# x tiles through DRAM from the sixth on, spread gate products, and zero rows written in step 14

## The diff under test

x goes through DRAM from tile 5 on instead of tile 11; attention tile 21 is turned on TensorE, so 21 tiles in place of 22 go through DRAM. The gate products stand in four portions, two in step 11 and two in step 12, the sums over columns at the end of step 12, and their reading moves to step 13. The zero rows and the table's first values are written in step 14 instead of step 6.

```diff
-        X_QUADS = 11
-        A_QUADS = 22
+        X_QUADS = 5
+        A_QUADS = 21
...
+        GATE_STEPS = (GATES + 2, GATES + 3)
...
-                if t == 6:
+                if t == 14:
                     store_pads()
...
-                if t == GATES + 2:
+                if t == GATE_STEPS[-1] + 1:
                     act.wait_ge(wog_full, 1)
...
-                if t == GATES + 2:
+                if t == GATE_STEPS[-1] + 1:
                     dve.wait_ge(wog_hi, 1)
...
-            def gate_products():
+            def gate_products(c):
 
                 pe.wait_ge(wot_read, KC)
+                for k in range(KC):
+                    mm_(bank[6][:, E * c:E * (c + 1)], wot[:, c, P * k:P * (k + 1)], gw[:, k, 0:E], start=(k == 0),
+                        stop=(k == KC - 1))
+
+            def gate_columns():
+
                 pe.wait_ge(gwb_done, 1)
-                for c in range(KC):
-                    for k in range(KC):
-                        mm_(bank[6][:, E * c:E * (c + 1)], wot[:, c, P * k:P * (k + 1)], gw[:, k, 0:E], start=(k == 0),
-                            stop=(k == KC - 1))
                 for k in range(KC):
                     ins = mm_(bank[6][:, KC * E:KC * E + 2 * E], ones[:], gw[:, k, :], start=(k == 0), stop=(k == KC - 1))
                 ins.then_inc(wog_full, 1)
...
+                if t in GATE_STEPS:
+                    gate_products(2 * GATE_STEPS.index(t))
                 v = tile_at(t, TURN_X)
...
-                if t == GATES + 2:
-                    gate_products()
...
+                if t in GATE_STEPS:
+                    gate_products(2 * GATE_STEPS.index(t) + 1)
                 b = routed_at(t, COUNTS)
...
+                if t == GATE_STEPS[-1]:
+                    gate_columns()
                 for k in EARLY_TURN.get(t, ()):
```

## What the kernel has to compute

```python
def _L0_attn_ref(x, ...):                 # on layernorm(x), x is 4 x 1024 x 512, 16 heads
    q, k, v = (heads(x @ w.T + b) for w, b in ...)
    qp, kp = elu(q) + 1, elu(k) + 1
    kv = einsum('bhsd,bhse->bhde', kp, v)
    z = einsum('bhsd,bhd->bhs', qp, kp.sum(axis=2))[..., None]
    attn = einsum('bhsd,bhde->bhse', qp, kv) / (z + EPS)
    return attn @ o_w.T + o_b

def _L0_ffn_ref(x, ...):                  # on layernorm(x), 8 experts, capacity 1280 rows each
    gates = softmax(x_flat @ gating_w)
    topk_w, topk_idx = top_k(gates, 2)    # weights normalised over the two
    buf = rows of x_flat gathered by expert, until the capacity is full
    out_e = relu(buf @ w1 + b1) @ w2 + b2
    return sum over the two experts of out_e * weight

x = x + _L0_attn_ref(_layernorm(x), ...)
x = x + _L0_ffn_ref(_layernorm(x), ...)
```

## Baseline

| | |
|---|---|
| median of three runs | 1976.94 us |
| profiled execution, its own time / its span | 1976.51 / 1974.9 us |
| busy: TensorE, VectorE, ScalarE, GpSimd | 98%, 52%, 32%, 41% |
| chain that ended last: TensorE | 94% |
| TensorE granted clock, 92 to 94 / 94 to 96 / 400 to 410 / 410 to 420 us | 0.71 / 0.50 / 0.84 / 0.82 |
| TensorE busy, 390 to 400 / 400 to 410 / 410 to 420 us | 8.77 / 4.85 / 9.47 us |
| DMA share, 34 to 38 / 46 to 50 / 120 to 140 / 140 to 160 us | 0.92 / 1.05 / 0.37 / 0.64 |
| zero rows issued (step 6) | 43.53 and 44.01 us |
| step 14: x tile 13 sent / its return issued / VectorE turns it (step 15) | 125.47 / 127.90 / 134.08 us |
| step 15: attention sums start / query product starts on TensorE | 140.37 / 142.08 us |

### One profiled run, no edit

One profiled execution on the slowest core, in us unless ns is written; L12 is line 12 of the kernel. 1 busy time (PEld: TensorE's weight loads), 2 busy tenths in 40 slices (PEclk: granted clock), 3 DMA queues, 4 the chain that ended last, 5 costly groups with the idle time before them and its releaser, 6 DMA issues.

```text
span 1974.9 us, 29396 instructions
## 1 busy us (share of the span) xinstructions
PE 1939.5 (98%) x10110; PEld 1711.1 (87%) x10111; DVE 1025.6 (52%) x1843; ACT 631.2 (32%) x977; POOL 805.0 (41%) x972
## 2 busy tenths in 40 slices
PE   8999999989999999999999999999999999999996
PEld 7899999978889989898888888888888988988985
DVE  5367788858534554455443624454436346345442
ACT  4444443435312432243222412332224224223321
POOL 2122236276653463345335234153352461550641
PEclk9999999999999999999999999999999999999998
DMA  7245555457122532153205403332054044143221
GB/s 188 77 123 166 147 163 153 126 139 232 42 41 43 147 76 37 22 164 80 32 12 138 105 18 73 108 80 32 11 138 102 20 117 116 28 108 100 53 43 21
DMA packets 151666, 178.89 MB, mean 91 GB/s; under 512 B 38320, under 2 KB 93232, under 8 KB 151600
## 3 DMA queue, kind: packets, MB, share of 16 engines
q1 hardware_dynamic: 121232, 134.68, 22.6%
q0 software_dynamic: 30368, 43.35, 13.0%
HBM read 124.59 MB, written 53.37 MB: 90 GB/s over the span
## 4 chain that ended last, share of the span: by engine, by line
PE 94%; DVE 2%; DMA 1%; issue 1%; ACT 1%; POOL 1%; SPq 0%; DVEq 0%; POOLq 0%; ACTq 0%
PE bank L1639 18%; PE bank L1642 18%; PE bank L1643 18%; PE pair_v L1639 8%; PE pair_v L1642 8%; PE pair_v L1643 8%; PE pair_o L1643 5%; PE pair_o L1642 5%; PE pair_o L1639 5%; PE bank L1766 1%; PE pair_o L1860 1%; PE pair_v L1860 1%; PE bank L1649 0%; DMA stage<-L_attn_v_w_dram 0%; DMA at<-a_quads 0%
## 5 line engine op out<-in xcount | busy, mean ns | idle before, releaser
L1150 DVE CAST h_hi<-h 128x512 fp32r<-128x512 f32 x320 | 142.3, 445 | 759.2 <-ACT h L862 758.8
L690 POOL DMA_INDIRECT out_dram<-ys,tab_s x80 | 134.5, 1681 | 651.9 <-DVE ys L1143 632.4
L657 POOL DMA_INDIRECT xg<-normed,quad_rows x304 | 305.5, 1005 | 103.4 <-issue 86.9
L1642 PE MATMUL bank<-w_lo,h_hi 128*128 128x512 f32 x752 | 295.1, 392 | 0.0
L1643 PE MATMUL bank<-w_hi,h_lo 128*128 128x512 f32 x752 | 294.8, 392 | 0.0
L1639 PE MATMUL bank<-w_hi,h_hi 128*128 128x512 f32 x752 | 293.0, 390 | 0.1
L862 ACT ACTIVATE h<-bank,b_cur 128x512 f32<-128x512 f32 x160 | 110.2, 689 | 505.2 <-PE bank L1643 504.9
L862 ACT ACTIVATE h<-pair_v,b_cur 128x512 f32<-128x512 f32 x160 | 110.3, 689 | 493.6 <-PE pair_v L1643 493.6
L1639 PE MATMUL bank<-et_hi,w_hi 128*128 128x384 f32 (+1 forms) x640 | 229.1, 358 | 4.6 <-DVE et_lo L1132 2.3
L1152 DVE TENSOR_TENSOR h_lo<-h,h_hi 128x512 fp32r<-128x512 f32 x320 | 223.2, 697 | 11.0
L1643 PE MATMUL pair_v<-et_hi,w_lo 128*128 128x384 f32 (+1 forms) x640 | 227.7, 356 | 0.0
(11 more groups left out here) (277 smaller groups left out, 3726.4 us busy)
## 6 DMA issues: line engine op xcount, KB each, us to landing
w_raw<-L_ffn_w_dram SPq DMA_DIRECT2D x128, 512.0 KB, 4.0
xb<-_attn_hidden_states_dram SPq DMA_DIRECT2D x32, 256.0 KB, 3.3
xr<-_attn_hidden_states_dram SPq DMA_DIRECT2D x32, 256.0 KB, 3.5
out_dram<-x SPq DMA_DIRECT2D x32, 256.0 KB, 3.6
normed<-x1n SPq DMA_DIRECT2D x32, 256.0 KB, 3.8
a_quads<-at SPq DMA_DIRECT2D x22, 256.0 KB, 2.3
at<-a_quads SPq DMA_DIRECT2D x22, 256.0 KB, 2.6
x_quads<-xn SPq DMA_DIRECT2D x21, 256.0 KB, 2.5
```

What stands on the lines that cost most here:

```text
L657: nc.gpsimd.indirect_dma_start(out=xg[:, h, P * a:P * (a + 1)], out_offset=None, in_=normed_quads, in_offset=bass.IndirectOffsetOnAxis(ap= ...
L690: nc.gpsimd.indirect_dma_start(out=out, out_offset=bass.IndirectOffsetOnAxis(ap=tab_s[:, h, 0:1].bitcast(I32), axis=0), in_=ys[:, h, :], i ...
L1150: ve_.tensor_copy(h_hi[:, mm % 4, :], h32[:, mm % 2, :]).then_inc(h_split_hi, 1)
L1642: mm_(out_, lh, rl, start=False, stop=False, skip_group_check=shared)
```

## Timing with the edit

New time over old: 1.0021, so close to no change.

The changed kernel takes 1980.98 us (median of 30 runs, 1976.07 to 1985.27) against 1976.96 us before (30 runs, 1974.14 to 1979.04). The ratio is 1.0021, 95% interval 1.0016 to 1.0027: slower by 4 us. The profiled executions took 1981.06 us (span 1979.4 us) and 1976.51 us (span 1974.9 us).

What follows compares the result with a forecast made beforehand. TensorE, busy almost without a gap, was taken to bound the kernel where the change acts. 2.4 + 1.6 + 6.8 - 5.5 - 0.6 = 4.7 us saved, 1976.9 to 1972.2 us, range 1966.5 to 1977.5 us.

Steps and rivals of the forecast that it cites:

- the strongest other way: Zero rows delay x tile 13, then both attention tile transfers; TensorE waits some 12 us, not 4.5; end about 1980 us.
- Six x tiles off TensorE, one attention tile back, 2.4 us: On TensorE, net five fewer tiles to turn at 0.48 us each; 2.4 us saved.
- the gate products spread, 1.6 us: Gate products in four places keep the clock up; about eight matmuls no longer lose 0.2 us each; 1.6 us saved.
- 0.6 us lost for the sixth x tile: The sixth x tile through DRAM queues behind the 14.5 us bias load; may cost 0.6 us.
- The last attention tile on TensorE, 6.8 us: Turning it on TensorE removes the 5.1 us wait for kvb and 1.7 us of slow matmuls after; 6.8 us saved.
- The zero rows, 5.5 us: In step 14, 4 MB delays x tile 13's return; about 4.5 us waiting plus 1 us lowered clock; 5.5 us lost.

## Review

### Why the prediction was wrong

It forecast 1972.2 us, 4.7 us faster; the kernel takes 1980.98 us, 4.0 us slower. The main cause is the writing of 4 MB of zero rows in step 14: SyncE issues it into the queue ahead of the return of x tile 13, VectorE stands 8.1 us for that tile, and steps 14 to 16 take 7.7 us more. With only that move made, the kernel before went from 1977.26 to 1982.95 us; with the same rows written in eight pieces behind the tiles' returns, the changed kernel went from 1980.98 to 1974.55 us. The second cause is that a gain that was counted in full didn't stay: of 7.2 us from a wait that went, TensorE gave back 5.1 us in waits behind GpSimd. Against the forecast the misses are 4.7 us there, 2.9 us near 330 us that nobody foresaw, and 2.2 us on the zero rows. The forecast named 1980 us as the strongest other way, with TensorE waiting 12 us at the zero rows; the time came out near it, but TensorE waited 4.5 us there, so that is no confirmation of it.

- **Six x tiles off TensorE, one attention tile back, 2.4 us; the gate products spread, 1.6 us; 0.6 us lost for the sixth x tile.** Right as a mechanism, and nearly in sum: without the tile that comes back, which is turned much later, 2.9 + 1.6 - 0.6 = 3.9 us were expected from step 4 to step 14, and 3.6 us were measured (0.3 + 3.3 us). That the sum fits is partly luck, since the parts differ. The attention tile that came back cost nothing: from the last matmul before its turning to the attention sums behind it TensorE takes 1.29 us, as it did without the turning, because it waited there for lgs. TensorE waited 1.5 and 0.2 us for kt, instead of 0.6, where the sixth x tile came late: it stands behind the bias load, behind which one issue of SyncE took 7.5 us. Spreading the gate products gave more: 3.3 us from step 10 to 14, less two turned tiles of 0.48 us, is 2.35 us, and the granted clock stayed at 1.00 from 88 to 112 us, where before it had fallen to 0.50.
- **The last attention tile on TensorE, 6.8 us.** This is the step that failed as reasoning. The wait and its slow stretch did go, 7.2 us by the timelines. But TensorE then waited 1.9 and 1.2 us for the PSUM tile of the output product, with the granted clock at 0.57 from 438 to 442 us, 5.1 us lost by 449 us. VectorE's residual addition frees that tile; it stands behind a normalisation on ScalarE, and that behind a scale that GpSimd works out after sixteen scatters, one each 1.28 us, and their landing. GpSimd's last scatter ended at 424.0 us before the change and at 427.3 us after it, while TensorE had come to be 0.7 us earlier; before, the long wait had let GpSimd catch up. With this tile moved alone the kernel took 1976.4 us against 1977.3; with half the scatters left out beside it, 1969.0 us. So removing the wait paid only once GpSimd was relieved. The forecast asked what ended the wait and not which engine was next.
- **The zero rows, 5.5 us.** Right mechanism, too small: 7.7 us. The return was forecast at 141.5 us on the old clock, 7.4 us behind its need, and VectorE stood 8.1 us. Waiting was forecast at 4.5 us and is 3.7 + 0.8 us; what was mis-sized is the clock behind it, 1 us forecast and 3.2 us by the difference, 7.7 - 4.5. The granted clock is 0.50 from 142 to 148 us, and 512-column matmuls advance by 0.43 us instead of 0.23 there.
- **Not foreseen, +2.9 us.** From step 16 to the last kp x vx. Near 330 us VectorE waits 3.7 us for an attention tile's return, and TensorE 2.6 us for kt; that step takes 15.9 us instead of 13.1. All four kernels with x through DRAM from tile 5 on show such a wait there (1.1 to 3.8 us on TensorE), the four with it from tile 11 on don't. Its size varies: with attention tile 21 back through DRAM the same step took 19.8 us, in an execution 5 us above that kernel's median. In the changed kernel a 16 KB packet of the instruction queue and an 8 KB one stand in the stretch in which that tile is sent. The DMA rows of that stretch, of the changed kernel first (321.8 to 325.5 us) and then of the kernel before (318 to 321 us):

```profile
GB/s 22 0 0 66 0 0 0 0 0 55 227 310 454 266 299 271 266 299 244 128 17 0 0 0 0 0 11 11 11 6 11 100 17 22 22 22 22 11 0 0
...
q8 instruction: 1, 0.02, 2.3%
q14 instruction: 1, 0.01, 0.9%
a_quads<-at SPq DMA_DIRECT2D x1, 256.0 KB, 3.9
```
```profile
GB/s 137 55 82 273 55 55 0 0 0 0 0 0 0 0 0 157 273 300 273 287 280 266 294 294 273 294 253 150 41 20 20 21 0 0 0 0 0 0 0 0
...
q8 instruction: 1, 0.02, 2.2%
a_quads<-at SPq DMA_DIRECT2D x1, 256.0 KB, 2.6
```

  Each has 40 slices. Both hold a 16 KB packet: in the changed kernel it stands out at 454 GB/s within the burst of the sending, before at 273 GB/s ahead of the burst. The sending landed after 3.9 us instead of 2.6, and the return after 5.4 instead of 2.6. The Trainium skill, "DMA: Bandwidth & Descriptors", section "Queues, rings and completion order", says that each DMA engine takes turns between its queues packet by packet. From that a large packet of another queue could hold up the part of a transfer that runs on its engine. That this is the cause here is not shown: no kernel moved the packet alone, and the cause of this term stays open.

The sum by the timelines, with 0.6 us of different start in its first term: -0.9 - 3.3 + 7.7 + 2.9 - 7.2 + 5.1 + 0.2 = +4.5 us between the two profiled executions, 4.0 us between the medians.

### What to carry to other kernels

Where several transfers share a queue, cost a large one by what is issued behind it and when that is needed: 4 MB in one piece cost 6 to 8 us over the two steps behind them, in eight pieces behind the urgent returns about 1 us. Before a wait is counted as a gain, look at which other engine uses it to catch up; there the gain ends, here within 40 us, in full when the tile was moved alone and 5.1 of 7.2 us in the changed kernel. And add the stretch of slow clock behind a wait of TensorE, here 3.2 us behind waits of 3.7 and 0.8 us, and about 2 us behind one of 1.9 us. Where a trace puts a wait down to "issue", go through all that the program makes the instruction wait for and compare when each ended.

### What the runs showed of the hardware

Issuing the DMA of a tile on SyncE took 0.3 to 0.5 us, but behind the 4 MB of zero rows issues took 1.2 to 2.9 us in step 14 and up to 5.2 us in step 6 (the changed kernel with the rows back in step 6), so a long transfer in the queue also held up the issuing engine. TensorE's wait of 1.9 us near 436 us was already followed by a granted clock of 0.57 from 438 to 442 us, the one of 3.7 us by over 6 us at 0.50. 32 small matmuls of 8 columns without a gap were followed by 0.50 too (94 to 96 us, before the change); in four groups of eight with large products between them the clock stayed at 1.00. GpSimd's table scatters followed each other 1.28 us apart, each 0.97 us and 0.30 us of issuing.
